# Transfers of 8 KB rows instead of 4 KB rows in a streaming spectral filter

**Profile.** The page is one execution under the profiler, slowest core; times in us unless marked ns, Lnnn a source line. Parts: engine busy times, 40 slices in busy tenths (PEclk is TensorE's granted clock), DMA queues, the critical chain, the costliest instruction groups (busy, mean ns, idle before and its releaser), DMA issues.

```text
span 1383.9 us, 32120 instructions
## 1 busy us (share of the span) xinstructions
PE 1180.1 (85%) x13876; PEld 777.1 (56%) x13876; DVE 923.2 (67%) x1525; ACT 316.4 (23%) x833; POOL 0.2 (0%) x4
## 2 busy tenths in 40 slices
PE   7888888988898888888888898888888888889865
PEld 3564655655565564655656565554654646556553
DVE  0476685667758576685667757577585776766677
ACT  2221312222131221322222132221322213232210
POOL 0000000000000000000000000000000000000000
PEclk9999999999999999999999999999999999999998
DMA  9969999999999999999999999999999999999949
GB/s 360 395 231 415 399 410 412 392 415 394 416 409 401 411 394 413 397 410 408 390 406 393 416 399 389 398 381 414 408 390 395 391 414 406 403 412 396 414 176 363
DMA packets 148699, 540.94 MB, mean 391 GB/s; under 512 B 16848, under 2 KB 17232, under 8 KB 148432
## 3 DMA queue, kind: packets, MB, share of 16 engines
q1 hardware_dynamic: 148560, 538.89, 97.9%
HBM read 270.39 MB, written 268.44 MB: 389 GB/s over the span
## 4 chain that ended last, share of the span: by engine, by line
PE 47%; DMA 25%; DVE 20%; ACT 4%; issue 3%; SPq 1%; DVEq 0%
PE ps L482 14%; DMA x_slots<-in_x 12%; DMA out<-x_slots 12%; DVE x_slots L720 9%; PE ps L421 7%; PE ps L463 5%; PE ps L583 5%; PE ps L534 4%; PE ps L445 3%; PE ps L439 3%; PE ps L543 2%; ACT image L651 2%; DVE spectrum L836 2%; PE ps L554 1%; PE ps L566 1%
## 5 line engine op out<-in xcount | busy, mean ns | idle before, releaser
L720 DVE TENSOR_TENSOR x_slots<-ps,x_slots 128x1024 f32<-128x1024 f32 x512 | 604.0, 1219 | 159.5 <-PE ps L482 159.5
L482 PE MATMUL ps<-room,w_out_sb 32*128 32x256 f32 x4096 | 296.8, 402 | 105.9 <-DVE x_slots L720 104.8
L421 PE MATMUL ps<-x_slots,w_in_sb 128*32 128x256 f32 x4096 | 288.9, 390 | 30.3 <-DMA x_slots<-in_x 28.8
L482 PEld LDWEIGHTS ps<-room,w_out_sb 32*128 32x128 f32 x4096 | 195.2, 185 | 193.5 <-issue 187.8
L612 ACT COPY projected<-ps 128x256 f32<-128x256 f32 x256 | 95.4, 372 | 423.3 <-PE ps L421 423.3
L421 PEld LDWEIGHTS ps<-x_slots,w_in_sb 128*32 128x32 f32 x4096 | 101.9, 109 | 141.1 <-DMA x_slots<-in_x 51.2
L445 PE MATMUL ps<-mats_sb 128*128 128x256 bf16 x1028 | 156.1, 279 | 4.3 <-DMA mats_sb<-in_mats 4.3
L463 PE MATMUL ps<-mats_sb,spectrum 128*128 128x128 f32 x1024 | 146.0, 286 | 4.6 <-DVE spectrum L836 4.6
L463 PEld LDWEIGHTS ps<-mats_sb,spectrum 128*128 128x128 f32 x1024 | 126.4, 194 | 32.3 <-issue 23.2
L713 DVE TENSOR_TENSOR image<-image,ps 128x128 f32<-128x128 f32 x128 | 50.5, 395 | 131.5 <-PE ps L439 131.4
L439 PE MATMUL ps<-mats_sb,projected 128*128 128x128 f32 x512 | 112.9, 303 | 20.1 <-ACT projected L612 17.6
(11 more groups left out here) (54 smaller groups left out, 547.2 us busy)
## 6 DMA issues: line engine op xcount, KB each, us to landing
x_slots<-in_x SPq DMA_DIRECT2D x512, 512.0 KB, 10.1
out<-x_slots SPq DMA_DIRECT2D x512, 512.0 KB, 9.6
bin_counts_sb<-in_bin_counts SPq DMA_DIRECT2D x1, 1150.5 KB, 16.8
mats_sb<-in_mats SPq DMA_DIRECT2D x1, 482.0 KB, 3.6
w_out_sb<-in_w_out_t SPq DMA_DIRECT2D x8, 16.0 KB, 10.1
theta_sb<-in_theta SPq DMA_DIRECT2D x1, 65.0 KB, 9.0
reach_sb<-in_reach SPq DMA_DIRECT2D x1, 65.0 KB, 11.0
w_in_sb<-in_w_in_t SPq DMA_DIRECT2D x1, 16.0 KB, 3.3
```

Source lines behind the costliest of these rows:

```text
L421: mm = nc.tensor.matmul(pj[BAND * j:BAND * j + BAND, :], w_in_sb[:, k, :], xs[:, b.slot(t), k, 2 * W * rows:2 * W * rows + 2 * W], start=( ...
L482: mm = nc.tensor.matmul(expanded[n % 3][:, bank, columns], w_out_sb[rows, e, P * k:P * k + P], y_sb[block % 4][rows, :], start=True, stop= ...
L720: nc.vector.tensor_tensor(rows, expanded[n % 3], rows, ALU.add).then_inc(added, 1)
```

**Old kernel.**

| what | before |
|---|---|
| time, median of 3 runs | 1384.73 us |
| time of the profiled execution | 1385.72 us |
| span of that execution | 1383.9 us |
| busy: PE, DVE, ACT | 1180.1 us (85%), 923.2 us (67%), 316.4 us (23%) |
| packets of the main queue | 148560, 538.89 MB, 97.9% of 16 engines' span |
| mean rate | 391 GB/s |
| SyncE's queue: load waits for a store to land | 382.0 us, 168 times |
| SyncE's queue: store waits for its add | 264.7 us, 239 times |
| chain of waits: PE, DMA, DVE | 47%, 25%, 20% |
| a load, from issue to landing (median) | 10.1 us |

**Task.**

```python
# x: (16, 256, 128, 128) f32
x_proj = einsum('mc,bchw->bmhw', w_in, x)
fs = fftshift(fft2(x_proj, norm='ortho'))
mag_avg = abs(fs).mean(axis=1)
energy = segment_sum(mag_avg * high_mask, bin_idx, 180)     # energy per direction
peak_angles = two highest peaks of the smoothed energy
gain = 1.2 near a peak, 0.8 elsewhere at high frequency, 1.0 at low frequency
x_enh = ifft2(ifftshift(fs * gain), norm='ortho').real
out = x + einsum('cm,bmhw->bchw', w_out, x_enh)
```

**Change tried.** Two tiles of one channel block are now one unit of 16 rows: a slot holds one unit, and loads and stores move a whole unit, 1 MB in rows of 8 KB. The units of the last two tiles are still loaded in halves, and the first two units of a batch are stored in halves. The order of stores and loads is rewritten in units; two spare units are requested together where the first one was, AHEAD goes from 3 to 2, the expansions are spread over the steps in another way, and 8 filler products are put ahead of the pause's projections.

```diff
-AHEAD = 3
+AHEAD = 2
-EXPANDS = [(s,) for s in range(9)] + [(9, 10), (11, 12), (13, 14), (15,), (), (), (), ()]
+EXPANDS = [(s,) for s in range(8)] + [(8, 9), (10, 11), (12, 13), (14, 15), (), (), (), (), ()]
...
-FIRST_STORES = 4
-STORES_PER_TILE = 3
-NEEDED = max(ADDED[t, k] for t in range(TILES - SPARE) for k in range(NK))
...
-STORES_BETWEEN = 3
+UNITS = TILES
+FIRST_STORES = 2
+NEEDED = UNITS - SPARE
+STORES_BETWEEN = 2
+def unit_of(t, k):
+    return NK * (t // 2) + k
+def store_parts(unit):
+    return 2 if unit < 2 else 1
...
-        xs = sb("x_slots", [P, SLOTS, NK, ROWS * W])
+        xs = sb("x_slots", [P, SLOTS, 2 * ROWS * W])
...
-            def load(b, t, k):
-                slot = b.slot(t)
-                if b.freed(t) > 0:
-                    sp.wait_ge(slot_free[slot][k], b.freed(t))
-                sp.dma_start(xs[:, slot, k], x_tiles[b.number, t][:, k]).then_inc(x_loaded[slot][k], 16)
+            def load(b, unit):
+                slot = b.slot(unit)
+                if b.freed(unit) > 0:
+                    sp.wait_ge(slot_free[slot], b.freed(unit))
+                sp.dma_start(xs[:, slot], x_units[b.number, unit // NK, unit % NK]).then_inc(x_loaded[slot], 16)
+            def load_late(b):
+                for t in (TILES - 2, TILES - 1):
+                    for k in range(NK):
...
+                        sp.dma_start(xs[:, slot, part_of(t)],
+                                     x_units[b.number, t // 2, k][:, part_of(t)]).then_inc(late_loaded[t % 2][k], 16)
+            def store(b, unit):
+                slot = b.slot(unit)
+                t, k = NK * (unit // NK), unit % NK
+                if store_parts(unit) == 2:
+                    for half_tile in (t, t + 1):
+                        sp.wait_ge(added, b.at(PAIRS, ADDED[half_tile, k]))
+                        sp.dma_start(out_units[b.number, unit // NK, k][:, part_of(half_tile)],
+                                     xs[:, slot, part_of(half_tile)]).then_inc(slot_free[slot], 16)
+                else:
+                    sp.wait_ge(added, b.at(PAIRS, ADDED[t + 1, k]))
+                    sp.dma_start(out_units[b.number, unit // NK, k], xs[:, slot]).then_inc(slot_free[slot], 16)
...
-                for i, (t, k) in enumerate(LATE_HALVES):
-                    due = min(FIRST_STORES + STORES_PER_TILE * i // NK, NEEDED)
+                for unit in range(SPARE, UNITS - NK):
+                    due = min(FIRST_STORES + 3 * (unit - SPARE) // 2, NEEDED)
                     for n in range(issued, due):
                         store(b.before(), n)
                     issued = due
-                    load(b, t, k)
+                    load(b, unit)
+                assert issued == NEEDED
+                load_late(b)
                 spare = 0
-                for n in range(issued, PAIRS):
-                    store(b.before(), n)
-                    if b.number + 1 < B:
-                        t, k = SPARE_HALVES[spare]
-                        if n >= ADDED[TILES - SPARE + t, k] - 1 + STORES_BETWEEN:
-                            load(b.after(), t, k)
-                            spare += 1
+                for unit in range(NEEDED, UNITS):
+                    store(b.before(), unit)
+                    if b.number + 1 < B and unit - NEEDED >= STORES_BETWEEN:
+                        for n in range(2 if spare == 0 else 1):
+                            load(b.after(), spare + n)
+                        spare += 2 if spare == 0 else 1
...
                 if b.number > 0:
+                    keep_warm(8)
                     for t in range(AHEAD):
                         project(b, t)
```

More of the change, by code:

```diff
@@ L57 @@
 ADDED = {pair: n + 1 for n, pair in enumerate(ORDER)}
-FIRST_STORES = 4
-STORES_PER_TILE = 3
-NEEDED = max(ADDED[t, k] for t in range(TILES - SPARE) for k in range(NK))
-LATE_HALVES = [(t, k) for t in range(SPARE, TILES) for k in range(NK)]
-SPARE_HALVES = [(t, k) for t in range(SPARE) for k in range(NK)]
-STORES_BETWEEN = 3
+UNITS = TILES
[6 more added lines that the diff above has]
+    return 2 if unit < 2 else 1
 HIGH_RATIO, ALPHA, BETA = 0.3, 1.2, 0.8
@@ L182, in spectral_filter @@
     onehot_len = sum((end - first) * (hi - lo) for first, end, lo, hi in tiers)
-    x_tiles = x.rearrange("b (k p) (t r) w -> b t p k (r w)", k=NK, r=ROWS)
-    out_tiles = out.rearrange("b (k p) (t r) w -> b t p k (r w)", k=NK, r=ROWS)
+    x_units = x.rearrange("b (k p) (u r) w -> b u k p (r w)", k=NK, r=2 * ROWS)
+    out_units = out.rearrange("b (k p) (u r) w -> b u k p (r w)", k=NK, r=2 * ROWS)
     with ExitStack() as ctx:
@@ L193, in sem @@
             return ctx.enter_context(nc.semaphore(name))
-        xs = sb("x_slots", [P, SLOTS, NK, ROWS * W])
+        xs = sb("x_slots", [P, SLOTS, 2 * ROWS * W])
+        part_of = lambda t: slice(ROWS * W * (t % 2), ROWS * W * (t % 2) + ROWS * W)
         mats_sb = sb("mats_sb", [P, mats.shape[1]])
@@ L273, in spectral_filter @@
         cleared = sem("cleared")
-        x_loaded = [[sem(f"x_loaded{s}_{k}") for k in range(NK)] for s in range(SLOTS)]
-        slot_free = [[sem(f"slot_free{s}_{k}") for k in range(NK)] for s in range(SLOTS)]
+        x_loaded = [sem(f"x_loaded{s}") for s in range(SLOTS)]
+        late_loaded = [[sem(f"late_loaded{part}_{k}") for k in range(NK)] for part in range(2)]
+        slot_free = [sem(f"slot_free{s}") for s in range(SLOTS)]
         projected = sem("projected_ready")
@@ L312, in at, with slot, loads, freed @@
                 return per_batch * self.number + n
[L314 to L322, removed]
+            def slot(self, unit):
+                return (UNITS * self.number + unit) % SLOTS
+            def loads(self, unit):
+                use = UNITS * self.number + unit
+                return sum(u % UNITS < UNITS - NK for u in range(use % SLOTS, use + 1, SLOTS))
+            def freed(self, unit):
+                use = UNITS * self.number + unit
+                return sum(16 * store_parts(u % UNITS) for u in range(use % SLOTS, use, SLOTS))
             def before(self):
@@ new lines, in load_late @@
+            def load_late(b):
+                for t in (TILES - 2, TILES - 1):
+                    for k in range(NK):
+                        slot = b.slot(unit_of(t, k))
+                        if b.freed(unit_of(t, k)) > 0:
+                            sp.wait_ge(slot_free[slot], b.freed(unit_of(t, k)))
+                        sp.dma_start(xs[:, slot, part_of(t)],
[11 more added lines that the diff above has]
+                    sp.dma_start(out_units[b.number, unit // NK, k], xs[:, slot]).then_inc(slot_free[slot], 16)
@@ L355, in step @@
             def step(b):
                 if b.number == 0:
-                    for t in range(TILES):
-                        for k in range(NK):
-                            load(b, t, k)
-                        if t == BANDS:
+                    for unit in range(UNITS - NK):
+                        load(b, unit)
+                        if unit == BANDS:
                             sp.wait_ge(cleared, 2)
@@ L368, in step @@
                             sp.dma_start(reach_sb[:], reach).then_inc(tables_in, 16)
+                    load_late(b)
                     sp.dma_start(counts_sb[:], bin_counts).then_inc(tables_in, 16)
-                    for t, k in SPARE_HALVES:
-                        load(b.after(), t, k)
+                    for unit in range(SPARE):
+                        load(b.after(), unit)
                     return
                 issued = 0
-                for i, (t, k) in enumerate(LATE_HALVES):
-                    due = min(FIRST_STORES + STORES_PER_TILE * i // NK, NEEDED)
+                for unit in range(SPARE, UNITS - NK):
+                    due = min(FIRST_STORES + 3 * (unit - SPARE) // 2, NEEDED)
                     for n in range(issued, due):
@@ L379, in step @@
                     issued = due
-                    load(b, t, k)
+                    load(b, unit)
+                assert issued == NEEDED
+                load_late(b)
                 spare = 0
-                for n in range(issued, PAIRS):
-                    store(b.before(), n)
-                    if b.number + 1 < B:
-                        t, k = SPARE_HALVES[spare]
-                        if n >= ADDED[TILES - SPARE + t, k] - 1 + STORES_BETWEEN:
-                            load(b.after(), t, k)
-                            spare += 1
+                for unit in range(NEEDED, UNITS):
[4 more added lines that the diff above has]
+                        spare += 2 if spare == 0 else 1
                 if b.number + 1 < B:
-                    for t, k in SPARE_HALVES[spare:]:
-                        load(b.after(), t, k)
+                    for unit in range(spare, SPARE):
+                        load(b.after(), unit)
             batches(step)
-            for n in range(PAIRS):
-                store(Batch(B - 1), n)
+            for unit in range(UNITS):
```

(17 more changed lines are left out.)

**Estimate beforehand.** The prediction took the transfers to bind, with the queue at 97.9% of the span. From 1384.7 us it took 28 for longer rows and 2 at start and end, then added 1 and 3: about 1359 us, range 1338 to 1381.

**Effect.** Slower: a run takes 3.5% more time than it did.

The kernel after takes 1432.03 us, the median of four runs (1427.76 to 1441.95), beside 1384.67 us before (1384.33 to 1389.16, four runs as well). The ratio is 1.0348, 95% interval 1.0297 to 1.0400: slower by 3.5%, some 47 us. Its profiled execution spans 1432.2 us.

A forecast was written before the change was run, and what follows sets the result against it.

The forecast's parts named there:

- What bounds the kernel: In the stream, the transfers bind: the queue's packets fill 97.9% of the span, and 419 GB/s is all it gives.
- The gain from 8 KB rows: In the stream, longer rows give 428 GB/s instead of 418: 1.9 us less a batch, 28 us over 15 periods.
- The coarser stores and loads: Across the run, coarser stores cost 2 to 3 us in all.
- The strongest way to the other side: Behind each pause, waiting stores and loads run the queue dry 3 us longer: about 1400 us; slower by over 0.5%: 0.10.
- One store fewer in the chain: In the chain, needing one unit's store instead of a 19th half spares about 1 us; under a queue limit, only shifts the dip.
- Two tiles in the pause: Two instead of three move about 2 us of projection and turn into the stream, where PE waits for loads anyway.

**Why the prediction was wrong.**

The prediction was 1359 us, faster, with 0.80 on faster; measured were 1432 us, slower by 3.5% (1.0348, 95% interval 1.0297 to 1.0400).

**The main cause.** The change makes each transfer wait in whole units of 1 MB on one in-order queue. A load waits for the landing of a store issued shortly before it, with one or two units queued behind; the queue runs short, and the stores that are ready stand behind the waiting load. Against the kernel before, the queue stood empty for 39 us more and the packets were slow for 45 us more. With nothing changed but the place of the spare loads, those taken ahead for the next batch (all but the first two behind the batch's last stores, where three had stood between them) the kernel took 1397.6 us instead of 1432.0: 34 of the 47 us. Two things change by that, as the ready stores no longer wait and more is queued behind the last one; their shares were not separated. With the rows put back to 4 KB under the same waits it took 1431.8 us, and with PE's new order alone on the old transfers 1393.4 us. So it is what waits for what, and neither the row nor, for the most part, PE. The kernel before had such loads between its stores too, but in halves, and lost less than 1 us a batch by them.

**What bounds the kernel (half right).** The prediction took a queue at 97.9% of the span for the limit, and so turned each nanosecond saved in a packet into time. The stretch between the first add and the batch's last landing is a loop as well: add, store lands, load lands, projection. The change lengthened it, from 53.2 to 55.0 us in the mean, of 3.5 us by which a turn grew. With whole-unit waits and the rows of 4 KB, the packets of the kernel before, the queue was still at 97.0% and the kernel took 1431.8 us: the share does not tell a queue that limits the kernel from one whose packets are slow and which stands idle now and then.

**The gain from 8 KB rows (right in the packet, lost in the sum).** Predicted: 428 GB/s at a full queue instead of 418, 2.4% more, 28 us in all. Measured: 424 GB/s in the mean of the stream's full windows instead of 415, 2.2% more, 309 ns for 8 KB against twice 159, 32 us less at the median packet and 4 us less of semaphore packets. That it came so near is in part luck. The speed of long rows was read off two windows of 1 us, at 436 and 433 GB/s; the third window of the same table of 9.2 KB rows has 397, and its packets take 352 ns in the median, which is 418 GB/s over 16 engines. And not all packets became long: 16384 of 4 KB stayed beside 57344 of 8 KB, where the prediction counted 65536 in all. The Trainium skill, page "DMA: Bandwidth & Descriptors", section "Why small descriptors are slow (HBM only)", tells of a fixed overhead for each packet; the trace agrees in kind, 9 ns for each packet saved. The kernel did not get those 36 us, since 84 us of slow packets and empty queue came with the change.

The same page, in "Measured (HBM→SBUF, 128 partitions, SWDGE, issued from GpSimd)", has the rule to batch transfers to 1 MiB or more for 75% of peak. Here it was no lever: transfers of 512 KB issued from SyncE ran at 415 GB/s in the mean with others queued behind them, and the kernel of 1 MB transfers at 247 to 364 where too few were.

**The coarser stores and loads (the step that failed).** The prediction took off "2 to 3 us in all" for them. It was some 5 us in each batch: by landings the seven loads taken ahead and the first one behind them lose 6.1 us a batch in the kernel after and 0.8 before; over the run the slow packets and the empty queue come to 84 us. The strongest way to the other side named just this, a queue that runs dry behind each pause, and priced it at 3 us a pause and 1400 us; it deserved the main place. What the trace of the kernel before could have told is in part this: a store of 512 KB issued with nothing else queued (at 81.9 and 1338.0 us) lands 2.7 us after its issue, some 1.4 us more than the 1.3 us that it takes behind others. The last load taken ahead waits for such a landing; before, four halves (5 us) were queued behind that store, now one unit of 2.5 us. By these numbers alone one unit would have been enough, and it was not: at 688 us, when the last load taken ahead was issued, the queue moved 74 GB/s for a microsecond. With four units behind that store it lost nothing.

**One store fewer in the chain (too small to see).** "About 1 us" spared by needing one unit's store instead of a 19th half: the last load landed 55.0 us after the first add instead of 53.2. Only with the spare loads behind the stores was it 52.4.

**Two tiles in the pause (right that it is cheap, missed how it costs).** The prediction put the moved work where PE waits anyway, and held the 8 fillers to be free. PE's part alone, on the old transfers, costs 8 us (1.0062, 1.0036 to 1.0087): with less work in the pause PE idles 1.5 us, and in about half of the turns the granted clock then drops to 0.50 (1.2 of 2.4 GHz) and the 32 products behind the mask take 5.46 us instead of 3.84. It was still needed: with three tiles in the pause under whole units the kernel took 1444.2 us, as PE waited in the pause for the units of its third tile.

**The end of the batch (missed).** The transform starts 3.5 us after the last landing instead of 2.4. The likely reason, not shown, is that tiles come in pairs, so the projections of four tiles (1.93 us each) start together when the last whole unit has landed; with the loads of those tiles cut in halves the start came back to 2.4 us in only 6 of 15 turns.

**What stays open.** With the spare loads moved, 12 us over the kernel before were left, split about evenly between the end of the batch and the pause. More filler in the pause cured the pause (3.74 us in all turns but the last) and lengthened the end of the batch by as much, 1399.5 us; halves for the last four tiles on top of that brought 1400.4. Why packets are slow in some stretches was not explained, and it is more than half of what the change lost in the transfers.

**What to carry to other kernels.**

Before transfers are made larger, look at what waits for what: where a load waits for the landing of an earlier store, the size of a transfer is the size of the step, and enough must be queued behind that store to last until the waiting load moves: here 2.5 us of transfers was too little, and 5 us in the kernel before and 10 us with the loads moved were enough. On an in-order queue, put no load that has to wait in front of stores that are ready; issue what is ready first. A queue share near 100% says that transfers are busy, not that shorter packets shorten the kernel (97.0% in a kernel of 1431.8 us, 97.9% in one of 1384.7 us with the same packets): add up the loop of waits as well, and count the packets' saving only where the queue stays full.

**What the runs showed of the hardware.**

- A transfer can be slow and not only late: in the kernel after the window from 700 to 705 us has a DMA share of 0.90 at 271 GB/s, where a full queue at 1.02 gives 426. Packets of 8 KB have a median of 309 ns and a 99th percentile of 878 ns, those of 4 KB 159 and 305 ns in the kernel before and 461 ns under whole-unit waits. Between 100 and 1290 us of the kernel after, packets took 20 to 28 ns more than their median in the mean while two to five transfers were under way, and 1 to 4 ns with six to eight; but with the loads moved behind the stores they took 40 ns more with seven under way, so a short queue alone does not account for it.
- The granted clock of PE fell in another place when it was held up in one. With filler that kept it at full speed in the pause, the kernel had stretches at 0.50 (1.2 GHz) ahead of 10 transforms instead of 3, one of them behind 4 us in which PE was busy for 1.71; time at half the clock was 45 us in the whole run before, 110 after, 81 with the loads moved, and 102 with the filler added to that.
